# A quarter of the transposed attention probabilities through fp16 halves and DMA instead of TensorE

## What was changed

The last two of the eight key tiles leave the path over TensorE. VectorE casts their 256 columns of `probs` to fp16 (`probs_hi`), GpSimd subtracts to get the low part (`probs_lo`), and one DMA transpose for each unit (`turn_probs`) turns both parts of both tiles into `probs_t16`. v is split likewise for these tiles, and their product with v is three fp16 terms (high x high, high x low, low x high). The masking of a unit now also waits for `probs_lo` of the buffer's last unit, and the cast waits for the transpose of four units before. The loads of q and k are spread over four steps, and some buffers share space (v with the buffer `m32`, its fp16 parts with `qk16`, the inverse sums with `o32`).

```diff
+KT = 6
+LOAD_QK = (57, 58, 59, 60), (0, 1, 2, 3)
...
-        v_op = sb("v_op", [P, KC, NT, P], F32)
+        v_op = sb("v_op", [P, KC, KT, P], F32)
+        v_op16 = sb("v_op16", [P, KC, 2, NT - KT, P], F16)
+        probs16 = sb("probs16", [P, 4, 2, (NT - KT) * P], F16)
+        probs_t = sb("probs_t", [P, 2, GH, KT, 2 * P], F32)
+        probs_t16 = sb("probs_t16", [P, 2, GH, 2, NT - KT, 2 * P], F16)
...
+            def turn_probs(r, u):
+                _, _, hh, qt = unit(u % UNITS)
+                k = u // 8
+                sp.wait_ge(*r.count("plo", u + 1))
+                if u % 8 == 0 and r.known("pv", k - 1):
+                    sp.wait_ge(*r.count("pv", k - 1))
+                sp.dma_start_transpose(
+                    probs_t16[:, k % 2, hh, :, :, P * qt:P * qt + P].rearrange("p a t q -> p (a t) q"),
+                    probs16[:, u % 4, :, :].rearrange("p a n -> p (a n)")
+                ).then_inc(r.of(u)[f"pt{u % 4}"], 16)
...
                 for s in range(r.plan.steps):
+                    for u in r.plan.unit_at(s, 2):
+                        turn_probs(r, u)
+                    if r.plan.own and s in LOAD_QK[1]:
+                        if s == LOAD_QK[1][0] and r.known("scores", 0):
+                            sp.wait_ge(*r.count("scores", 0))
+                        load_qk(r, 1, r.now["qk1"], LOAD_QK[1].index(s))
...
-                    for j in range(4):
+                    for j in range(min(4, KT - 4 * half)):
                         k = 4 * half + j
                         mm = pe.transpose(t_ps[:, half, P * j:P * j + P], probs[:, buffer(u), P * k:P * k + P],
                                           ident32[:, :])
...
+                if tiles[-1] >= KT:
+                    for i in range(4):
+                        pe.wait_ge(*r.count(f"pt{i}", 16 * (2 * k + 2)))
...
+                    for i, (v_part, p_part) in enumerate(TERMS):
+                        for hh in range(GH):
+                            at = slice(DH * hh, DH * hh + DH)
+                            mm = pe.matmul(o_ps[at, 0:2 * P], v_op16[:, g, v_part, t - KT, at],
+                                           probs_t16[:, k % 2, hh, p_part, t - KT, :],
+                                           start=False, stop=(t == NT - 1 and i == 2))
...
                 if r.known("tp", before + 1):
                     dve.wait_ge(*r.count("tp", 2 * before + 2))
+                    dve.wait_ge(*r.count("plo", before + 1))
...
-                nc.vector.tensor_copy(probs_t[:, u // 8 % 2, hh, 4:8, P * qt:P * qt + P],
-                                      t_ps[:, 1, :].rearrange("p (k q) -> p k q", k=4)).then_inc(r.of(u)["copy1"], 1)
+                nc.vector.tensor_copy(probs_t[:, u // 8 % 2, hh, 4:KT, P * qt:P * qt + P],
+                                      t_ps[:, 1, 0:(KT - 4) * P].rearrange("p (k q) -> p k q", k=KT - 4)
+                                      ).then_inc(r.of(u)["copy1"], 1)
+
+            def probs_hi(r, u):
+                turned = f"pt{u % 4}"
+                dve.wait_ge(*r.count("exp", u + 1))
+                if r.known(turned, u // 4):
+                    dve.wait_ge(*r.count(turned, 16 * (u // 4)))
+                nc.vector.tensor_copy(probs16[:, u % 4, 0, :], probs[:, buffer(u), KT * P:N]).then_inc(r.of(u)["phi"], 1)
...
                     for u in r.plan.unit_at(s, 2):
                         copy_half(r, u)
+                    for u in r.plan.unit_at(s, 1):
+                        probs_hi(r, u)
                     side(r, s)
...
+            def probs_lo(r, u):
+                pool.wait_ge(*r.count("phi", u + 1))
+                nc.gpsimd.tensor_tensor(probs16[:, u % 4, 1, :], probs[:, buffer(u), KT * P:N], probs16[:, u % 4, 0, :],
+                                        ALU.subtract).then_inc(r.of(u)["plo"], 1)
...
                 for s in range(r.plan.steps):
+                    for u in r.plan.unit_at(s, 1):
+                        probs_lo(r, u)
                     side(r, s)
```

More of the change, by code:

```diff
@@ L116, in __init__ @@
         assert len({p[0] for p in pieces}) == len(pieces) and self.pieces[-1][0] < steps - 2
-        self.copies = [p[1:] for p in self.pieces if p[1] in "ma"]
+        self.copies = [p[1:] for p in self.pieces if p[1] in "mav"]
     def turn_step(self, job):
@@ L335, in gnn_kernel @@
             "v",
+            "vhi", "vlo",
+            "phi", "plo",
+            "pt0", "pt1", "pt2", "pt3",
+            "vhop0", "vhop1",
             "qkept", "kkept",
@@ L379, in o_lo, with copied @@
                               ALU.subtract).then_inc(r.of(k)["olo"], 1)
+        def copied(plan, kind, index):
+            return m32[:, plan.copies.index((kind, index)) % 2, :]
         def message_lo(eng, r, tile):
@@ L474, in keep_v, with load_qk @@
                 if n == 0 and r.plan.own:
[L475 to L485, removed]
+                    for name in ("vop0", "vop1", "vhop0", "vhop1"):
+                        sp.wait_ge(r.now[name], 16)
+                if n:
+                    sp.wait_ge(r.now["vkept"], 16 * n)
+                if 2 * n < KT:
+                    sp.wait_ge(r.now["v"], n + 1)
+                    sp.dma_start(v_rows[:, 2 * n:2 * n + 2, :],
+                                 copied(r.plan, "v", n).rearrange("p (t c) -> p t c", t=2)).then_inc(r.now["vkept"], 16)
+                else:
+                    sp.wait_ge(r.now["vlo"], 1)
+                    sp.dma_start(v16_rows, v16).then_inc(r.now["vkept"], 16)
+            def load_qk(r, g, done, rows, nodes=slice(0, N)):
+                for which, part, to in ((0, rows // 2, q_op), (1, rows % 2, k_op)):
+                    sp.dma_start(to[DH * rows:DH * rows + DH, GH * g:GH * g + GH, nodes],
+                                 qk_dram[which, part, g].rearrange("(h p) n -> p h n", p=DH)[:, :, nodes]
+                                 ).then_inc(done, 16)
             def load_v(r, g):
@@ L500, in a_round @@
                     load_x(r, i, b)
[L501 to L504, removed]
                 for s in range(r.plan.steps):
+                    for u in r.plan.unit_at(s, 2):
[4 more added lines that the diff above has]
+                        load_qk(r, 1, r.now["qk1"], LOAD_QK[1].index(s))
+                    if r.plan.own and r.plan.front and s in LOAD_QK[0]:
+                        if s == LOAD_QK[0][0]:
+                            sp.wait_ge(r.now["qkept"], 64)
+                            sp.wait_ge(r.now["kkept"], 64)
+                            sp.wait_ge(r.now["scores"], UNITS - 8)
+                        load_qk(r, 0, r.now["qk0"], LOAD_QK[0].index(s))
                     for g in range(KC):
@@ L522, in a_round @@
                         sp.wait_ge(r.now["kkept"], 32)
-                        load_qk(r, 0, r.now["qk0"], slice(0, N // 2))
+                        for rows in range(4):
+                            load_qk(r, 0, r.now["qk0"], rows, slice(0, N // 2))
                     for i in r.plan.piece_at(s, "a", 2):
@@ L528, in a_round @@
                         arrive(sp)
-                if r.plan.front:
+                if r is SETUP:
                     sp.wait_ge(r.now["qkept"], 64)
                     sp.wait_ge(r.now["kkept"], 64)
-                    if r.plan.own:
-                        sp.wait_ge(r.now["scores"], UNITS - 8)
-                    load_qk(r, 0, r.now["qk0"], slice(N // 2 if r is SETUP else 0, N))
+                    for rows in range(4):
+                        load_qk(r, 0, r.now["qk0"], rows, slice(N // 2, N))
                 if r.was:
@@ L602, in times_v @@
                         pe.wait_ge(r.now[("vop0", "vop1")[g]], 16)
-                for t in tiles:
[L604 to L607, removed]
+                if tiles[-1] >= KT:
+                    for i in range(4):
+                        pe.wait_ge(*r.count(f"pt{i}", 16 * (2 * k + 2)))
+                    if k in (0, 1):
+                        pe.wait_ge(r.now[("vhop0", "vhop1")[g]], 16)
+                for t in tiles:
+                    if t < KT:
+                        for hh in range(GH):
+                            at = slice(DH * hh, DH * hh + DH)
+                            pe.matmul(o_ps[at, 0:2 * P], v_op[:, g, t, at], probs_t[:, k % 2, hh, t, :],
+                                      start=(t == 0), stop=False)
+                        continue
+                    for i, (v_part, p_part) in enumerate(TERMS):
+                        for hh in range(GH):
+                            at = slice(DH * hh, DH * hh + DH)
+                            mm = pe.matmul(o_ps[at, 0:2 * P], v_op16[:, g, v_part, t - KT, at],
+                                           probs_t16[:, k % 2, hh, p_part, t - KT, :],
+                                           start=False, stop=(t == NT - 1 and i == 2))
                 if tiles[-1] == NT - 1:
@@ L810, in copy_v @@
                 act.wait_ge(r.now["side"], r.plan.fill("v", n))
-                if r.known("vkept", n):
```

(28 more changed lines are left out.)

37 lines of the change are left out of this document (22 added, 15 removed).

## The program it belongs to

```python
h = relu(layernorm(x))
q, k, v = (split_heads(h @ W.T + b) for W, b in ((Wq, bq), (Wk, bk), (Wv, bv)))   # 8 heads of 32
scores = einsum('bhqd,bhkd->bhqk', q, k) / sqrt(32)
attn = softmax(where(adj == 0, -inf, scores))
x = x + merge_heads(einsum('bhqk,bhkd->bhqd', attn, v)) @ Wo.T + bo
h = relu(layernorm(x))
a = adj.astype(float32)
x = x + a.sum(1)[None, :, None] * (h @ Wi.T + b) + einsum('ij,bjo->bio', a, h @ Wj.T)
```

## The kernel as it stood

| | before |
|---|---|
| time, median of 3 runs | 1473.51 us (1471.97 to 1474.11) |
| the profiled execution: time / span | 1474.44 us / 1472.6 us |
| TensorE busy | 1369.6 us (93%) |
| VectorE busy | 1155.6 us (78%) |
| ScalarE busy | 1113.6 us (76%) |
| GpSimd busy | 543.7 us (37%) |
| mean granted TensorE clock | 0.987 of full speed |
| DMA queue of SyncE, share of 16 engines' span | 33.6% |

### One profiled run, no edit

The page is one execution under the profiler, slowest core; times in us unless marked ns, Lnnn a source line. Parts: engine busy times, 40 slices in busy tenths (PEclk is TensorE's granted clock), DMA queues, the critical chain, the costliest instruction groups (busy, mean ns, idle before and its releaser), DMA issues.

```text
span 1472.6 us, 33260 instructions
## 1 busy us (share of the span) xinstructions
PE 1369.6 (93%) x12352; PEld 966.6 (66%) x12352; DVE 1155.6 (78%) x2324; ACT 1113.6 (76%) x2034; POOL 543.7 (37%) x805
## 2 busy tenths in 40 slices
PE   3599998999999998999989998999999999899995
PEld 2366666677667775677766775677756777567654
DVE  5488888877888787977888777887788878787863
ACT  4388787877788786887878777787878878787762
POOL 1122243533444333532435334353345334241242
PEclk9799999999999999999999999999999999999998
DMA  6752146311732127321453206421173113510011
GB/s 219 184 110 45 37 94 130 73 51 45 154 92 51 51 61 155 75 51 45 101 129 66 59 30 151 96 52 51 52 165 87 39 57 84 126 23 15 23 23 44
DMA packets 174731, 117.55 MB, mean 80 GB/s; under 512 B 73440, under 2 KB 157920, under 8 KB 174560
## 3 DMA queue, kind: packets, MB, share of 16 engines
q1 hardware_dynamic: 174560, 115.31, 33.6%
HBM read 64.95 MB, written 33.55 MB: 67 GB/s over the span
## 4 chain that ended last, share of the span: by engine, by line
PE 75%; DVE 5%; issue 3%; ACT 1%; DMA 0%; POOLq 0%; POOL 0%; DVEq 0%; SPq 0%
PE t_ps L590 24%; PE o_ps L606 15%; PE s_ps L579 13%; PE side_ps L703 7%; PE side_ps L691 5%; PE side_ps L652 4%; PE side_ps L678 3%; PE side_ps L663 2%; DVE probs L912 2%; PE o_ps L614 1%; DVE probs_t L919 1%; DVE stats L942 1%; DVE base L976 0%; ACT qk L803 0%; PE s_ps L703 0%
## 5 line engine op out<-in xcount | busy, mean ns | idle before, releaser
L912 DVE CUSTOM_DVE_ANT_0 probs<-s_ps,mask_add 128x1024 f32<-128x1024 f32 x512 | 626.1, 1223 | 215.4 <-PE s_ps L579 188.2
L765 ACT ACTIVATE probs<-probs,neg_max 128x1024 f32<-128x1024 f32 x512 | 589.2, 1151 | 145.9 <-DVE neg_max L912 143.7
L590 PEld LDWEIGHTS t_ps<-ident,probs 128*128 128x128 f32 x4096 | 476.5, 141 | 155.5 <-DVE probs_t L919 39.1
L590 PE MATMUL t_ps<-ident,probs 128*128 128x128 f32 x4096 | 547.1, 275 | 32.5 <-DVE probs_t L919 25.3
L771 ACT COPY probs_t<-t_ps 128x512 f32<-128x512 f32 x512 | 297.2, 580 | 136.0 <-PE t_ps L590 123.4
L919 DVE COPY probs_t<-t_ps 128x512 f32<-128x512 f32 x512 | 348.4, 680 | 2.7 <-PE t_ps L590 2.7
L579 PE MATMUL s_ps<-k_op,q_op 128*128 128x512 f16 x1024 | 308.5, 383 | 15.9 <-DMA k_op<-qk_next 10.3
L606 PE MATMUL o_ps<-probs_t,v_op 128*32 128x256 f32 x4096 | 273.5, 385 | 0.0
L606 PEld LDWEIGHTS o_ps<-probs_t,v_op 128*32 128x32 f32 x4096 | 107.2, 109 | 86.9 <-issue 42.4
L579 PEld LDWEIGHTS s_ps<-k_op,q_op 128*128 128x128 f16 x1024 | 86.1, 98 | 108.6 <-issue 65.8
L367 POOL TENSOR_TENSOR h<-h 128x512 f16<-128x512 f32 x58 | 68.0, 1173 | 167.8 <-DVE h L958 167.8
(11 more groups left out here) (72 smaller groups left out, 1131.6 us busy)
## 6 DMA issues: line engine op xcount, KB each, us to landing
x_in<-in_x SPq DMA_DIRECT2D x64, 256.0 KB, 2.8
qk_next<-qk SPq DMA_DIRECT2D x64, 256.0 KB, 2.3
q_op<-qk_next SPq DMA_DIRECT2D x60, 256.0 KB, 6.4
k_op<-qk_next SPq DMA_DIRECT2D x60, 256.0 KB, 7.3
v_next<-v SPq DMA_DIRECT2D x32, 256.0 KB, 2.2
v_op<-v_next SPq DMA_DIRECT2D x16, 512.0 KB, 7.7
out<-base SPq DMA_DIRECT2D x32, 256.0 KB, 2.2
probs_t<-in_adj SPq DMA_DIRECT2D x8, 512.0 KB, 12.3
```

The source lines that it names most:

```text
L590: mm = pe.transpose(t_ps[:, half, P * j:P * j + P], probs[:, buffer(u), P * k:P * k + P], ident32[:, :])
L765: nc.scalar.activation(at, at, ACT.Exp, bias=neg_max[:, u:u + 1], scale=-1.0, accum_out=row_sum[:, u:u + 1]).then_inc(r.now["exp"], 1)
L912: nc.vector.tensor_tensor_reduce(out=probs[:, buffer(u), :], in0=s_ps[:, u % 2, :], in1=mask_add[:, 2 * qb + qt, :], scale=-1.0, scalar=3e ...
```

## Expected

TensorE was taken to bound the kernel, busy 1369.6 of 1472.6 us. From 1473.5 us, 137 leave TensorE and about 45 return as waits, giving about 1380 us, range 1335 to 1440; chance of faster 0.86.

## Timing with the edit

Change in run time: -0.44%.

The changed kernel takes 1466.52 us (median, 1463.65 to 1470.20) against 1473.79 us before, a ratio of 0.9956 with a 95% interval of 0.9947 to 0.9966. It is faster, by 0.44%, where 6.3% were forecast.

What follows compares the result with a forecast made beforehand.

Steps and rivals of the forecast that it cites:

- the term for this return: Of the 137 us freed on TensorE, about 45 were expected to return as waits on VectorE and the split's buffers.
- 137 us leave TensorE: On TensorE, two of eight transposes of every unit go, 134 ns each over 512 units: 137 us less work.
- the product with v of the two tiles costs as much as before: On TensorE, 24 single-pass instructions replace 16 of 67 ns (1.07 us a block); 34 us more to 17 less, put at zero.
- VectorE stays near 1160 us: VectorE's eviction shrinks from 680 to about 410 ns and it gains a 280 ns cast, staying near 1160 us.
- GpSimd stays under 900 us: GpSimd gains 512 subtractions of 674 ns, 345 us on 543.7 us, and stays under 900 us.
- Masking may wait for the subtraction: Masking waits for GpSimd before reusing a probability buffer; at 674 ns every unit, about 1560 us; chance of slower 0.11.
- The DMA transposes have several steps before the product reads them: Probability transposes by DMA, half the size of one landing in 3.1 us, have several steps before the product needs them.

## Afterwards

### Why the prediction was wrong

The forecast was about 1380 us with a range of 1335 to 1440; the kernel takes 1466.5 us. The main cause: the freed time is real, but the added work gives nearly all of it back. With the change made but without the cast, the subtraction and the DMA transposes the kernel took 1363.6 us against 1473.8 before, 110 us less; with them it takes 1466.5, so 103 of the 110 us return. The step that failed is the term for this return: the forecast put it at 45 us, as waits on VectorE and on the split's buffers. Most of the 103 us came from places which that term did not price: SyncE's queue, where the transposes delay other transfers, GpSimd's hold on VectorE's casts, and one task of GpSimd that comes in a burst. That the kernel came out faster at all, as was given a chance of 0.86, it owes to 7 us.

Put back piece by piece, the 103 us are:

| kernel | us | step |
|---|---|---|
| without cast, subtraction and transposes | 1363.6 | |
| with the casts and a subtraction of 16 columns | 1375.6 | +12 |
| and the transposes by DMA | 1403.0 | +27 |
| and the whole subtraction | 1430.3 | +27 |
| and the clearing of semaphores in one stretch and the batch's first products at steps 7, 9 and 11 (the changed kernel) | 1466.5 | +36 |

The sizes hold for this order of adding; the transposes alone, without cast and subtraction, cost 21 us (1384.5). The three kernels in the middle have the clearing spread and the products later; the first and the last have both as in the changed kernel. No run has these two edits without any added work, so the 12 and the 21 us hold what they do there.

- *137 us leave TensorE* (512 units, two transposes of 134 ns each): nearly right. Without the added work TensorE was busy for 119.8 us less (1369.6 to 1249.8) and the kernel took 110 us less, with VectorE's eviction smaller as well. That the product with v of the two tiles costs as much as before (1.07 us a block) was near enough: its fp16 terms are busy for 57.8 us over 64 blocks, 0.90 us each.
- *VectorE stays near 1160 us*: it measured 1190.0. The eviction was 413 ns, as estimated (410). The cast was 372 ns, where 280 was taken from a like cast, that of the messages: it takes 280 when GpSimd is idle and is held while GpSimd works, as in a cast of 0.88 us that ended 0.14 us after GpSimd's operation did. The Trainium skill, SBUF — State Buffer, section SBUF: two separate sides, says that VectorE and GpSimd share one pair of ports, and that an operation which needs it holds it to its end while the other engine's waits; these two durations agree. The cast of the messages itself went from 280 to 521 ns. With the subtraction cut to 16 of 256 columns VectorE was busy for 38.2 us less and the kernel took 27 us less; how these 27 us divide between held casts and waits for the subtraction is not shown.
- *GpSimd stays under 900 us*: 912.7 measured, 62% of the span, and here the average misled. GpSimd had a task of about 6 us in each batch, waiting for and clearing the last batch's semaphores, that cost nothing while no engine needed it. Now every masking needs GpSimd's subtraction of three units before; masking waited up to 3.9 us behind the clearing. With the clearing spread over 16 steps the kernel took 1448.7 us, 18 less.
- *Masking may wait for the subtraction*: named as the strongest way to be slower, at 674 ns for every unit. The mechanism was there and a tenth as large: 34.9 us in 17 waits.
- *The DMA transposes have several steps before the product reads them*: true of them (median 2.5 us to land, and the cast waits 3.7 us in all for their buffers), but the question was what they do to other transfers, which was put at nothing. SyncE issues all transfers in one order, and each transpose takes it 1.19 us. At the end of a batch the loads of k then went out 2.3 to 2.8 us apart in place of 0.95, and TensorE waited 37.6 us for k where it waited 15.1 without the transposes, a difference of 22.5 us beside the 27 in the table. The transposes also raised the DMA queue's share from 33.6% to 62.3%, and where a batch starts, with 2 MB of q and k to load, a stretch stood at 1.07 of the 16 engines' time. There TensorE waited for a turned h that was issued behind loads and transposes and landed after 6.9 us, where 3.1 was the median before. With the first products of the batch two steps later the kernel took 1453.1 us, 13 less; with this and the clearing spread 1430.3.
- *What was not in the sum at all*: a wait costs more than its length, since TensorE's matmuls behind it run slower. Twelve that take 1.47 us took 2.74 after 6.3 us of idling, at a granted clock of 0.50, the lower level (1.2 GHz). Over the kernel, the same 11840 matmuls were busy for 1287.6 us in the changed kernel and 1249.8 without the added work; the mean granted clock was 0.963 and 0.982.

What stays open: how far the transposes cost by their place in SyncE's queue alone, and how far by bytes, by small packets (73,440 under 512 bytes before, 360,416 after) and by the turning. A plain copy of the same bytes in place of the transposes gave 1452.6 us, 14 below the changed kernel. One transpose for two units, in the kernel with both edits, gave 1440.2, 10 above the kernel with one for each unit: TensorE waited 7 us less for k, and the cast 32 us more for the transposes.

### What to carry to other kernels

When the engine that sets the end is relieved by others, price each added operation at the stretch where its engine or queue is fullest, not by its share of the span: list what the helper engine does in bursts (clearing semaphores here) and what shares its queue (the loads of the next batch), and move those first. Take the price of a like operation from a stretch where the other engines are as busy as they will be: the like cast taken here went from 280 to 521 ns itself. Two edits of order alone, the clearing spread and the first products of a batch two steps later, brought the change from 0.4% to 2.9%; with the loads of q and k and one turned h moved as well it came to 1425.5 us, 3.2% below the kernel before. Loads issued earlier help only when nothing urgent stands behind them: the same shift cost 30 us in the changed kernel and 18 in the one with the two edits; with the urgent transpose put ahead of the loads the latter was 5 us faster, which is at the edge of the noise.

### What the runs showed of the hardware

- Loads moved to ScalarE's DMA queue did not relieve the transposes on SyncE's: the cast's wait for them rose from 2.2 to 57.4 us, and the kernel took 1465.7 us against 1430.3.
- One DMA transpose of 256 KB takes SyncE 1.23 us to issue and one of 128 KB 1.19 us, where a load of k of 256 KB takes 0.43; halving the number of transposes did not help (1440.2 us against 1430.3).
- A cast of 256 columns on VectorE took 0.28 us with GpSimd idle. Half of those that began while GpSimd worked ended 0.15 to 0.16 us after its operation.
- GpSimd's subtraction of 16 columns takes 241 ns and of 256 columns 702 ns, so about 0.2 us of it does not depend on the size.
- ScalarE casts 256 columns in 414 ns, about as VectorE with GpSimd at work beside it (387 ns); half of the casts moved there left the time as it was (1425.9 against 1425.5 us).
